# A two-layer kernel on Trainium2: first query tiles between the down products of the second stage, attention biases and doubled keys on GpSimd, the norm guard inside the query product

## The diff under test

On PE the second half's down products are no longer one run of four tiles: two tiles, then the four transposes of the first half, a third tile, the first two query tiles, and then the fourth tile. The transposes of the second half, the value and key rows of the second half and the null rows move later.

On DVE the preparation (null selector, key scale, masks) moves into units 8, 9 and 11 of the second stage. `biases` is gone; all eight tiles are on GpSimd. One over the standard deviation is a root on ACT (`input_std`) and a reciprocal on DVE in place of two GpSimd operations. Copies of the values and of the null values move to ACT. The product into `k_dup` moves to GpSimd. In `q_norm` the separate maximum is gone: one instruction takes the minimum of the reciprocal and 1e12 and multiplies by the queries. `norm_stats(1)`, `normed(1)` and `turned(1)` now stand inside the query loop.

On GpSimd the split of the query weights waits for the second routing (`v_comb`), and of the expert weights six are split before the position bias is masked, and the seventh after `v_lo` reaches 5, which is when DVE has finished `act_lo` of the first half.

```diff
@@ -515,7 +515,8 @@
             for n in range(CH_N):
                 if n == CH_Q:
                     position_rstd(0, 1)
-                    pool.wait_ge(v_lo, 2 * HALVES)
+                    position_rstd(1, 4)
+                    pool.wait_ge(v_comb, 2)
                 split(n)
                 if n == C_PAIRS:
...
-            pool.wait_ge(v_comb, 2)
-            low_w1(0)
-            low_w1(1)
+            for e in range(6):
+                low_w1(e)
+            pool.wait_ge(v_lo, 5)
+            low_w1(6)

             pool.wait_ge(ld["bias_r"], 16 * BPT)
             for s in range(BPT):
...
-            for s in range(HALVES):
-                pool.wait_ge(v_var, s + 1)
-                rstd_of(s, slice(s * HT, (s + 1) * HT))
-                pool.wait_ge(v_xn, s + 1)
-                if s == 0:
-                    low_w1(5)
-                    low_w1(6)
...
             def masked_bias(t):
                 pool.tensor_tensor(att_bias[:, t, :, 0:LEN], base_bias[:, :, :],
                                    mask_add[:, t, :].unsqueeze(1).broadcast_to([P, HEADS, LEN]), ALU.add)\
                     .then_inc(pool_bias, 1)

-            for t in range(5, TILES):
+            masked_bias(0)
+            pool.wait_ge(v_xn, 2)
+            for t in range(1, 5):
                 masked_bias(t)

-            pool.wait_ge(v_kv, 1)
+            pool.wait_ge(v_kv, 2)
             pool.wait_ge(ld["null"], 16)
             pool.tensor_tensor(k_sq, k_tok, k_tok, ALU.mult).then_inc(pool_k, 1)
             pool.wait_ge(pool_k, 1)
             pool.tensor_tensor(k_tok, k_tok, s_dup[:, :].unsqueeze(1).broadcast_to([P, TILES + 1, DH]), ALU.mult)\
                 .then_inc(pool_k, 1)
+            pool.wait_ge(pool_k, 2)
+            pool.wait_ge(v_kr, 1)
+            pool.tensor_tensor(k_dup, k_tok.unsqueeze(2).broadcast_to([P, TILES + 1, 2, DH]),
+                               k2rn[:, :].unsqueeze(2).unsqueeze(3).broadcast_to([P, TILES + 1, 2, DH]), ALU.mult)\
+                .then_inc(pool_k, 1)
+            for t in range(5, TILES):
+                masked_bias(t)
...
@@ -721,6 +714,14 @@

             for e in range(2, M_EXP - 1):
                 high_w1(e)
+            act.activation(tables[:, 0:1], eps[:, 0:1], ACT.Sqrt)
+
+            def input_std(s):
+                act.wait_ge(v_var, s + 1)
+                cols = slice(s * HT, (s + 1) * HT)
+                act.activation(std[:, cols], mv[:, cols, 1], ACT.Sqrt, bias=eps[:, 0:1]).then_inc(act_std, 1)
+
+            input_std(0)
             copy_hi(4)
...
-            copy_hi(5)
+            input_std(1)
             for t in range(TILES):
+                if t == 2:
+                    copy_hi(5)
                 if t >= 1:
                     q_root(t)
-                if t == 3:
-                    act.wait_ge(v_n2, 1)
-                    act.activation(k2rn[:, :], k2sum[:, :], ACT.Sqrt).then_inc(act_sqrt, 1)
                 if 1 <= t < TILES - 1:
                     q_squares(t + 1)
                 if t >= 1:
                     q_turned(t - 1)
-                if 4 <= t < 7:
-                    turned_keys(t - 4)
-            act.activation(std[:, 1:2], eps[:, 0:1], ACT.Exp)
+                if t == 3:
+                    value_rows(0)
+                    value_rows(1)
+                    act.wait_ge(v_n2, 1)
+                    act.activation(k2rn[:, :], k2sum[:, :], ACT.Sqrt).then_inc(act_kn, 1)
+                if 5 <= t:
+                    turned_keys(t - 5)
+            act.activation(tables[:, 1:2], eps[:, 0:1], ACT.Exp)
...
@@ -1069,12 +1084,15 @@
             pe.wait_ge(v_rp, 8)
             pe.wait_ge(v_hid, 2 * C_BLK + 2 * F_BLK)
             pe.wait_ge(v_mul, 2 * C_PAIRS + 2 * F_PAIRS)
-            for t in range(HT):
+            def second_down(t):
                 for b in range(F_BLK):
                     mm = down_tile(1, t, b, b == 0, b == F_BLK - 1)
-                    if t == 2 and b == F_BLK // 2:
-                        turn_tiles(0)
-            mm.then_inc(pe_down, 1)
+                return mm
+
+            second_down(0)
+            second_down(1)
+            turn_tiles(0)
+            second_down(2)

             def kv_rows(s):
...

-            kv_rows(0)
             q_rows(0)
             q_rows(1)
-            turn_tiles(1)
-            null_rows()
-            kv_rows(1)
+            second_down(3).then_inc(pe_down, 1)
+            kv_rows(0)
+
             def turn_keys(c):

-                pe.wait_ge(v_k, 1)
+                pe.wait_ge(pool_k, 3)
...
             for t in range(TILES):
-                if t == 0:
-                    pe.wait_ge(v_T, 6)
+                if t == 1:
+                    turn_tiles(1)
                 if t + 2 < TILES:
...
                     scores(0)
                 q_turn(t)
-                if 3 <= t < 6:
-                    turn_keys(t - 3)
+                if t == 1:
+                    kv_rows(1)
+                if 4 <= t < 7:
+                    turn_keys(t - 4)
             scores(1)
+            null_rows()

             def null_turn(t):
+                if t == 0:
...
+                if u == 8:
+                    for h in range(2):
+                        rows = slice(h * DH, (h + 1) * DH)
+                        dst = nv_sel[rows, :, :].rearrange("p b h -> p (b h)")[:, h:h + 18 * 7 + 1:18]
+                        ins = dve.tensor_copy(dst, nv_col[rows, 0:1].broadcast_to([DH, HB]))
+                    ins.then_inc(v_nv, 1)
+                if u == 9:
+                    link(dve.tensor_tensor(s_dup[:, :], qk_scale[:, 0, :], qk_scale[:, 1, :], ALU.mult))
+                    link(dve.tensor_scalar(s_dup[:, :], s_dup[:, :], ATT_SCALE, None, ALU.mult))
+                if u == 11:
+                    link(dve.tensor_scalar(mask_add[:, :, :], mask_u8[:, :, :], 1.0, -MASKED, ALU.subtract, ALU.mult))
                 if u >= 12:
...
             def normed(s):
-                dve.wait_ge(pool_rstd, s + 1)
+                cols = slice(s * HT, (s + 1) * HT)
+                dve.wait_ge(act_std, s + 1)
+                link(dve.reciprocal(rstd[:, cols], std[:, cols]))
...
-            dve.wait_ge(pool_bias, BPT)
-            biases((0, 1))
             normed(0)
-            biases((2,))
             dve.wait_ge(pe_xT, 3)
             dve.wait_ge(v_small, 4)
             turned(0, bank(4), 4, scale=vec[:, V_GN:V_GN + 1], lo=False)
-            biases((3,))
             query_low(0)
-            biases((4,))
-            norm_stats(1)
-            keys_and_values(0)
-            normed(1)
...
             def q_norm(t):
-                dve.wait_ge(act_sqrt, 1 + t + (t > 3))
-                link(dve.tensor_tensor(rn[:, t, :], rn[:, t, :], norm_eps[:, :], ALU.max))
+                dve.wait_ge(act_sqrt, t + 1)
                 link(dve.reciprocal(rn[:, t, :], rn[:, t, :]))
                 if t >= 2:
                     dve.wait_ge(pe_qT, t - 1)
-                dve.tensor_tensor(q_hat[:, t % 2, :].rearrange("p (h d) -> p h d", d=DH),
-                                  ps[:, 2 * (t % 2):2 * (t % 2) + 2, :].rearrange("p b (h d) -> p (b h) d", d=DH),
-                                  rn[:, t, :].unsqueeze(2).broadcast_to([P, HEADS, DH]), ALU.mult)\
+                dve.scalar_tensor_tensor(q_hat[:, t % 2, :].rearrange("p (h d) -> p h d", d=DH),
+                                         rn[:, t, :].unsqueeze(2).broadcast_to([P, HEADS, DH]), 1.0 / NORM_EPS,
+                                         ps[:, 2 * (t % 2):2 * (t % 2) + 2, :]
+                                         .rearrange("p b (h d) -> p (b h) d", d=DH), ALU.min, ALU.mult)\
                     .then_inc(v_qhat, 1)
...
-            def normed_keys():
-                dve.wait_ge(act_sqrt, 5)
+            def key_scales():
+                dve.wait_ge(act_kn, 1)
                 link(dve.tensor_scalar(k2rn[:, :], k2rn[:, :], NORM_EPS, None, ALU.max))
-                link(dve.reciprocal(k2rn[:, :], k2rn[:, :]))
...
+                dve.reciprocal(k2rn[:, :], k2rn[:, :]).then_inc(v_kr, 1)
+
+            for t in range(TILES):
                 q_sum(t)
                 if t == 1:
-                    keys_and_values(1)
+                    normed(1)
+                if t == 2:
+                    query_low(1)
+                if t == 4:
+                    key_scales()
                 q_norm(t)
+                if t == 0:
+                    norm_stats(1)
+                if t == 1:
+                    dve.wait_ge(pe_xT, 4)
+                    turned(1, bank(7), 4, scale=vec[:, V_GN:V_GN + 1], lo=False)
                 if t == 2:
+                    key_rows(0)
+                    key_rows(1)
+                if t == 3:
                     key_norms()
-                if t == 3:
-                    normed_keys()
```

(4 more changed lines are left out.)

82 lines of the change are left out of this document (26 added, 56 removed).

## The program it belongs to

```python
# layer 0, cond: 8 experts of width 64, top 2, and a shared part (leaky relu gates)
# layer 0, ffn: 16 experts of width 64, top 4 of 2 groups, and a shared part
y = einsum('enm,emh->enh', silu(g) * u, w_down)        # "second stage" below
x = x + combine(y) + shared
# layer 1, cond: attention, 16 heads of 64, one shared key and value head, one null key
xn = ln(x, g_norm)
q = (xn @ Wq)                 # 128 -> 16 heads * 64
k, v = split(xn @ Wkv)        # 128 -> 64 and 64
k, v = concat([null_k, k]), concat([null_v, v])
q = q / max(norm(q), 1e-12) * q_scale
k = k / max(norm(k), 1e-12) * k_scale
sim = einsum('bhid,bjd->bhij', q, k) * 8 + rel_bias    # masked, causal
out = ln(softmax(sim) @ v @ Wout, g_out)
# layer 1, ffn: 8 experts of width 512, top 2, gelu
```

## Baseline

| | us |
|---|---|
| median of 3 runs | 281.5 (281.12 to 282.96) |
| the profiled execution | 281.76 |
| its span | 280.0 |
| PE busy | 250.6 |
| DVE busy | 227.5 |
| ACT busy | 144.8 |
| GpSimd busy | 101.1 |

### One profiled run, no edit

The page is one execution under the profiler, slowest core; times in us unless marked ns, Lnnn a source line. Parts: engine busy times, 40 slices in busy tenths (PEclk is TensorE's granted clock), DMA queues, the critical chain, the costliest instruction groups (busy, mean ns, idle before and its releaser), DMA issues.

```text
span 280.0 us, 5211 instructions
## 1 busy us (share of the span) xinstructions
PE 250.6 (90%) x1876; PEld 200.0 (71%) x1876; DVE 227.5 (81%) x451; ACT 144.8 (52%) x239; POOL 101.1 (36%) x145
## 2 busy tenths in 40 slices
PE   7989998999997866777799879899999999999992
PEld 6767466877896855565668556687888888888882
DVE  7697769767778889888787868779999788878884
ACT  2575332255600333658533436558776877778550
POOL 2898430104386745100447776442012101011000
PEclk9999999999999799999999999999999999999999
DMA  7992701000200050000030010002455000000002
GB/s 168 237 266 28 258 5 37 4 0 6 45 0 2 0 155 0 0 2 0 18 102 2 2 40 1 2 1 69 160 159 218 0 2 1 0 1 2 0 0 76
DMA packets 25017, 14.51 MB, mean 52 GB/s; under 512 B 11808, under 2 KB 21701, under 8 KB 24992
## 3 DMA queue, kind: packets, MB, share of 16 engines
q1 hardware_dynamic: 24448, 13.89, 18.1%
q0 software_dynamic: 544, 0.29, 0.7%
HBM read 13.55 MB, written 0.62 MB: 51 GB/s over the span
## 4 chain that ended last, share of the span: by engine, by line
PE 58%; DVE 27%; POOL 8%; issue 4%; ACT 2%; POOLq 0%; DVEq 0%
PE ps L889 14%; PE ps L891 13%; PE ps L890 13%; PE ps L986 3%; DVE arena L1598 3%; PE ps L1054 3%; DVE n L1589 2%; PE ps L950 2%; PE ps L1010 2%; POOL arena L597 2%; POOL rstd L618 2%; DVE arena L1663 1%; DVE arena L1345 1%; PE ps L898 1%; DVE xc L1671 1%
## 5 line engine op out<-in xcount | busy, mean ns | idle before, releaser
L889 PE MATMUL ps<-act_hi,w_hi 128*128 128x512 f32 x120 | 48.6, 405 | 2.0 <-DVE arena L1438 1.2
L830 ACT ACTIVATE att_bias<-ps,bias 128x512 f32<-128x512 f32 x64 | 43.5, 688 | 12.6 <-PE ps L891 12.5
L891 PE MATMUL ps<-act_hi,w_lo 128*128 128x512 f32 x120 | 47.0, 392 | 0.0
L890 PE MATMUL ps<-act_lo,w_hi 128*128 128x512 f32 x120 | 46.9, 390 | 0.0
L1753 DVE TENSOR_TENSOR g_lo<-att_bias,g_hi 128x1024 fp32r<-128x1024 f32 x32 | 40.9, 1288 | 0.6
L889 PEld LDWEIGHTS ps<-act_hi,w_hi 128*128 128x128 f32 x120 | 22.5, 188 | 7.5 <-issue 2.9
L891 PEld LDWEIGHTS ps<-act_hi,w_lo 128*128 128x128 f32 x120 | 22.5, 188 | 5.2
L890 PEld LDWEIGHTS ps<-act_lo,w_hi 128*128 128x128 f32 x120 | 22.6, 188 | 4.3
L710 ACT ACTIVATE xc<-ps 128x512 f32<-128x512 f32 x18 | 10.8, 598 | 19.1 <-PE ps L891 19.1
L1054 PEld LDWEIGHTS ps<-f_down,arena 128*128 128x128 f32 x144 | 18.8, 202 | 0.5
L648 ACT ACTIVATE act_hi<-act_T 128x512 fp32r<-128x512 f32 x6 | 3.8, 627 | 29.4 <-DVE act_T L1297 18.4
(11 more groups left out here) (288 smaller groups left out, 594.0 us busy)
## 6 DMA issues: line engine op xcount, KB each, us to landing
arena<-gate_m SPq DMA_DIRECT2D x16, 256.0 KB, 4.8
w_stage<-in_L_ffn_W SPq DMA_DIRECT2D x9, 256.0 KB, 2.9
w_stage<-in_L_ffn_W SPq DMA_DIRECT2D x1, 1792.0 KB, 8.0
x_tok<-in_x SPq DMA_DIRECT2D x2, 256.0 KB, 3.2
w_stage<-in_L_ffn_w_gate SPq DMA_DIRECT2D x1, 512.0 KB, 4.9
w_stage<-in_L_ffn_w_up SPq DMA_DIRECT2D x1, 512.0 KB, 6.6
w_stage<-in_L_cond_Wq SPq DMA_DIRECT2D x1, 512.0 KB, 5.5
f_down<-in_L_ffn_w_down SPq DMA_DIRECT2D x1, 512.0 KB, 5.9
```

Of the source, the lines that this page charges most:

```text
L830: act.activation(gelu[:, k % 2, b, :], bank(b), ACT.Gelu, bias=bias1[:, c:c + 1])\
L889: pe.matmul(dst, wh, xh, start=first, stop=False)
L890: pe.matmul(dst, wh, xl, start=False, stop=False)
L891: return pe.matmul(dst, wl, xh, start=False, stop=last)
```

## Forecast, written ahead of the run

DVE was taken to set the pace from 83.4 to 134 us. 7.4 + 3.7 - 0.4 - 0.6 - 0.3 - 0.5 + 0.2 = 9.5 us off the 281.5 median gave 272.0, range 269.8 to 276.2.

## On the chip

| | before | after |
|---|---|---|
| median | 282.01 (4 runs) | 273.53 (272.77 to 275.52, 4 runs) |
| the profiled execution | 281.76 | 273.56 |
| its span | 280.0 | 271.8 |
| mean granted clock of TensorE | 0.993 | 0.982 |

What follows compares the result with a forecast made beforehand.

Steps and rivals of the forecast that it cites:

- the three cases of a gain: Faster by over 1%: forecast (0.76), GpSimd late with doubled keys (0.09, 275 us), collisions (0.06, 276 us); given as 0.92.
- second stage: Query-weight split moved to 55.2: gain of 0 to 1.2 us, taken as 0.2 because it may collide with position-norm operations.
- head, to the first query product: From the gate products' end at 83.4: first query product at 90.6 instead of 97.99, 7.4 us gained.
- from there to the first q_hat: q_hat(0) at 95.1 instead of 106.19: 3.7 us more, as second-half statistics and normalization move into the loop.
- loop, with 0.5 for collisions: q_hat(0) to q_hat(7): 0.4 us longer net, 26.3 us, plus 0.5 for collisions at act_lo(1) and the like.
- last q_hat to the second scores read: Tail: tile 0's scores need k_diag, whose last ACT copy stands behind tile 6's query copy; 0.6 us lost.
- null rows before the values: Tail: null rows now stand between scores and first values; 0.3 to 1.0 us late, taken as 0.3.
- behind it, near 160: After the second tile's scores: work starts from the scores with no date of its own, so earlier gains are kept.
- A later stage longer than before: Listed among the signs in the profile after that would show the prediction wrong; no size given.
- The guard: Query loop: removing the separate maximum before the reciprocal saves 0.21 us seven times, 1.5 us.
- The clock rival: PE waits up to 2 us keep its clock at 0.50 from the first query tiles on: 290 us, chance 0.03.
- q_hat at half rate: Query loop: new q_hat form takes 2.3 us instead of 1.22, 6.9 us over eight tiles, 279 us; chance 0.04.

Runs made afterwards that it cites:

- prep_alone: Kernel before, with only the preparation moved from the third stage's head to DVE's units 8, 9 and 11 of the second stage: 278.11 us against 282.1.
- split_late: Kernel after, with GpSimd's query-weight split also waiting until DVE has passed the second stage's position norm: 273.44 us.
- half_keys: Kernel after, with the later query-weight split and half of each big key copy on DVE instead of ACT: 272.14 us, ratio to before 0.9616.
- split_early: Kernel after, with the query-weight split back at its place in the kernel before, without the wait for the gates: 275.45 us.
- filled_wait: Kernel after, with seven extra discarded products on PE in its 1.67 us wait behind the first q_hat's turns: 273.81 us.
- again: Kernel after, rerun with nothing edited, as the yardstick: 273.68 us, ratio to before 0.9701.
- keys_on_dve: Kernel after, with the product that doubles the scaled keys on DVE instead of GpSimd: 277.79 us, ratio to before 0.9857.

## Afterwards

### Why the prediction was right, and where a size was off

The forecast, its likeliest case and its range were right; of its 9.5 us, 8.2 to 8.5 came. Two of its own additions are slightly off (the loop's items give 0.3 and not 0.4, the three cases of a gain 0.91 and not 0.92), which changes nothing. By its own terms, in the profiled executions:

| term | predicted | measured |
|---|---|---|
| second stage | 0.2 | 0.57 (gate products end at 82.81, before 83.38) |
| head, to the first query product | 7.4 | 7.43 |
| from there to the first q_hat | 3.7 | 3.63 |
| loop, with 0.5 for collisions | -0.9 | -1.73 |
| last q_hat to the second scores read | -0.6 | -1.00 |
| null rows before the values | -0.3 | -0.06 |
| behind it, near 160 | 0 | -0.64 |
| sum | 9.5 | 8.20 |

**The head** came out step by step: normalized tile ready at 86.7 (87.1 predicted), transposes at 87.04 behind two down tiles (87.7), act_lo at 0.69 us as taken from the add of the same size, the first query product at 89.99 (90.6), with nearly all the difference from the second stage, whose end was held at 83.4 there. The preparation, costed at 3.2, moved the tile by 3.29 in `prep_alone` and the time by 4.0: without the 3.46 us wait PE's transposes were no longer at half clock, and less of DVE's work met GpSimd's.

**The second stage**: the collision that the prediction put there came (0.81 and 1.28 us), and cost 0.7 to 1.0 us by the traces with the later split (first query product at 88.95 in `split_late`, 89.33 in `half_keys`). It had been priced at returning almost the whole gain of 1.2; the move kept 0.5 to 0.6 (`split_early`, and the end of the gate products).

**The loop was the term mis-sized**: it got 1.73 us longer, where the forecast had 0.4 and 0.5 for collisions. Three things stand in it. act_lo(1) took 1.25 in place of 0.68 us, 0.57, which is the 0.5 of the sum. The clock fell for tile 3, 0.54 (`filled_wait`). And the roots of tiles 6 and 7 stood behind key copies of 1.21 us on ACT: DVE waited 1.69 us for them, where the kernel before waited 1.11 (0.83 and 0.28), 0.58 more. The prediction followed what its moves put on DVE and PE and only for the tail what they put on ACT, which took on the value rows and had the key copies moved from tiles 4 to 6 to tiles 5 to 7. It also named "about 2.9 us from tile to tile at the end"; the last two periods took 3.71 and 3.30, though the kernel before had 3.68 and 3.13 with the maximum in them. With the forecast's 0.4 the three would make 2.1 us and not 1.73. Some 0.1 of the difference are the second half's statistics, normalization and act_T, booked at 3.95 and taking 3.81; the rest lies in small items that the runs do not tell apart. How much a lighter ACT would give is open too: moving half of the copies to DVE gave 0.16.

**The tail**, 1.00 for 0.6, has the same cause: the first scores start 0.14 us behind ACT's last key copy. **A later stage longer than before** was named as a sign of being wrong, and it came, small: 0.64 us, from the fall of the clock near 160. It is what the forecast had at nothing. **GpSimd** was hidden, as said: k_dup took 2.11 us (2.8 estimated), ended at 114.33 (114.3), and PE did not wait for it. What it bought was under-told: the row of 1.36 us is not its worth, since on DVE it would have met GpSimd's additions, left PE waiting and with it the clock at 0.50, and stood ahead of a full ACT (4.2 us in all).

**The guard** was booked with 0.21 for each tile. In the kernel before that was right for four periods of seven, and the loop as a whole gained 0.25, because act_lo, a fall of the clock and one root took the rest; in the kernel after it is worth 3.4, because GpSimd's bias additions and key operations then stand beside it and, in the run with the guard, hold two maxima for over 1 us each.

**The clock** rival was right in kind and small in size: waits of 1.7 us were followed by falls, but of some 3.4 us near 101, after which it rose in the middle of the loop. The longest, in `again` and `keys_on_dve`, lasted 6.8 us. In no trace did it stay down, as the price of 290 us needed. **q_hat at half rate**: excluded, 1.22 us for 1024 columns.

### What to carry to other kernels

A small VectorE operation with two SBUF inputs costs what GpSimd is doing beside it, here 1.3 us for 0.17: before work moves to GpSimd, fold or move such operations out of its way, and price the two edits together. When two engines get lighter, follow the third through every step of the loop; here ScalarE's key copies, which held one root by half a microsecond before, held two and the first scores. And at a wait of PE the clock may fall or not, from one execution to the next: before a late engine is blamed, look at the clock of the products it waited for, and compare executions of equal mean clock, or the traces up to the point where the clocks part.

### What the runs showed of the hardware

- The granted clock can fall to 0.50 in one execution and not in the next of the same program: in `again` it fell at the first scores, for 6.8 us, and the second tile's scores were read 2.6 us later, with everything before equal to 0.02 us. In eight traces of the kernel after and its variants PE waited 1.67 to 1.69 and 0.85 to 1.06 us near 100, and it fell there in seven; in the two with the first wait filled, in none. Against a simple rule stands the kernel before, which waited 2.31 us at the same work with its clock at 1.00. That the waits cause the fall is likely by the filled runs, and not shown.
- Two copies of 64x8 took 1.95 us in `split_late` beside GpSimd's split, and 0.34 in the kernel after, where the split had ended: the copies, which have one SBUF input, were held as well.
- A product of 1152 elements for each partition with two broadcast operands took 2.11 us on GpSimd, 1.36 on DVE alone and 2.12 on DVE beside GpSimd.
